# Gated layer: squares split in two parts on GpSimd, their sums over a head by two f32r products in place of one in fp32

**Profiler page.** The page is one execution under the profiler, slowest core; times in us unless marked ns, Lnnn a source line. Parts: engine busy times, 40 slices in busy tenths (PEclk is TensorE's granted clock), DMA queues, the critical chain, the costliest instruction groups (busy, mean ns, idle before and its releaser), DMA issues.

```text
span 2394.2 us, 35168 instructions
## 1 busy us (share of the span) xinstructions
PE 2098.2 (88%) x13686; PEld 1626.9 (68%) x13686; DVE 1364.5 (57%) x2731; ACT 1036.9 (43%) x1835; POOL 800.3 (33%) x1019
## 2 busy tenths in 40 slices
PE   4688898795899999999999999688888878889987
PEld 4655565575788888878788888466666557666655
DVE  4477655355566666665657575545555525656543
ACT  2323333351455555555555555343444434334332
POOL 5539993373133324332324243470000333000001
PEclk9876888795999999999999999899898979999878
DMA  2000000110111112121212021120000100000000
GB/s 96 28 1 2 1 2 1 38 45 32 29 53 45 62 36 62 45 62 36 63 36 71 29 78 32 44 64 8 2 2 1 54 22 23 2 1 2 2 1 36
DMA packets 40436, 74.68 MB, mean 31 GB/s; under 512 B 4912, under 2 KB 5552, under 8 KB 40272
## 3 DMA queue, kind: packets, MB, share of 16 engines
q1 hardware_dynamic: 29248, 54.01, 6.8%
q10 hardware_dynamic: 10544, 17.83, 2.9%
q0 software_dynamic: 480, 0.60, 0.1%
HBM read 69.80 MB, written 2.23 MB: 30 GB/s over the span
## 4 chain that ended last, share of the span: by engine, by line
PE 69%; DVE 14%; POOL 5%; issue 5%; ACT 5%; DMA 2%; ACTq 1%; SPq 0%; DVEq 0%; POOLq 0%
PE PS L1554 42%; PE PS L1775 4%; PE PS L1673 3%; PE PS L1887 3%; PE PS L1733 2%; PE PS L1755 2%; DVE small L1241 2%; PE PS L1831 2%; PE PS L1726 1%; ACT fa L935 1%; PE PS L1751 1%; PE PS L1894 1%; PE PS L1897 1%; PE PS L1895 1%; DVE fa L1439 1%
## 5 line engine op out<-in xcount | busy, mean ns | idle before, releaser
L1554 PE MATMUL PS<-wC,xT 128*128 128x256 f32 (+3 forms) x1968 | 326.8, 322 | 17.7 <-DVE xT L1334 4.5
L1554 PEld LDWEIGHTS PS<-wC,xT 128*128 128x128 f32 x1968 | 282.2, 200 | 50.0 <-ACT fa L952 6.8
L1241 DVE TENSOR_REDUCE small<-PS 128x3 f32<-128x384 f32 (+1 forms) x384 | 213.4, 598 | 150.7 <-PE PS L1733 149.3
L935 ACT ACTIVATE fa<-PS 128x384 f32<-128x384 f32 (+1 forms) x384 | 180.7, 524 | 258.0 <-PE PS L1758 257.8
L613 POOL CAST wC<-stage 128x512 fp32r<-128x512 f32 x110 | 70.0, 636 | 498.0 <-PE PS L1554 388.5
L1554 PE MATMUL PS<-xT,wC 128*128 128x256 f32 x1728 | 229.5, 292 | 1.9 <-DMA scratch_G<-fa 1.9
L1554 PE MATMUL PS<-rt,wC 128*128 128x256 f32 x1728 | 228.3, 291 | 0.0
L1554 PEld LDWEIGHTS PS<-xT,wC 128*128 128x128 f32 x1728 | 214.4, 193 | 16.7 <-issue 13.1
L1554 PEld LDWEIGHTS PS<-rt,wC 128*128 128x128 f32 x1728 | 212.5, 191 | 15.3 <-issue 15.3
L1554 PE MATMUL PS<-wC 128*128 128x512 f32 x768 | 191.7, 406 | 22.8 <-POOL wC L783 22.8
L1554 PEld LDWEIGHTS PS<-wC 128*128 128x128 f32 x768 | 144.7, 189 | 70.1 <-issue 41.1
(11 more groups left out here) (265 smaller groups left out, 4028.1 us busy)
## 6 DMA issues: line engine op xcount, KB each, us to landing
fa<-scratch_G ACTq DMA_DIRECT2D x66, 256.0 KB, 4.2
stage<-in_w_l1a_q SPq DMA_DIRECT2D x36, 256.0 KB, 3.0
stage<-in_w_l1a_g SPq DMA_DIRECT2D x36, 256.0 KB, 3.1
stage<-in_w_l1a_o SPq DMA_DIRECT2D x32, 256.0 KB, 2.7
stage<-in_w_l1a_kv SPq DMA_DIRECT2D x18, 256.0 KB, 2.9
stage<-in_w_l2a SPq DMA_DIRECT2D x12, 256.0 KB, 2.6
stage<-in_w_l3a SPq DMA_DIRECT2D x12, 256.0 KB, 2.6
x<-in_x SPq DMA_DIRECT2D x4, 512.0 KB, 8.7
```

The lines of the kernel that those rows point to most:

```text
L935: E.sig(act.activation(V.pt[:, 2 * (i % 2) + j, 0:cols], PS[:, j, 0:cols], ACT.Exp, scale=c["scale"]), "pt")
L1241: E.sig(dve.tensor_reduce(nm[:, o_ % 2, 0:n, h:h + 1].rearrange("p t h -> p (t h)"), PS[:, 2 + j, 0:384 if c["causal"] else 512].rearrange ...
L1554: ins = pe.matmul(dst, a, b_, start=(i == 0), stop=(i == len(terms) - 1), skip_group_check=True)
```

**Timings so far.**

- time, median of 3 runs: 2383.16 us (2381.11 to 2386.9)
- profiled execution, own time: 2396.15 us
- its span in the trace: 2394.2 us, mean granted clock 0.909
- PE busy: 2098.2 us (88%)
- DVE busy: 1364.5 us (57%)
- ACT busy: 1036.9 us (43%)
- POOL busy: 800.3 us (33%)
- chain that ended last: PE 69%, DVE 14%, POOL 5%, issue 5%, ACT 5%, DMA 2%
- 975 to 1087 us, one group of four steps: PE busy 110.45 of 112.00 us, POOL 38.09 us, clock 1.00

**Reference program.**

```python
scores = jnp.einsum('bhnid,bhnjd->bhnij', qc, kc)
y_intra = jnp.einsum('bhnij,bhnjd->bhnid', scores * decay, xc)
...
y = (y_intra + y_inter).reshape(B, H, L, D).transpose(0, 2, 1, 3)
rms = jnp.sqrt(jnp.mean(jnp.square(y), axis=-1, keepdims=True) + RMS_EPS)
y = y / rms * gnorm_w
gate = (hidden_states @ Wg.T).reshape(B, L, H, D)
y = y * (gate * jax.nn.sigmoid(gate))
return y.reshape(B, L, H * D) @ Wo.T
```

**Modification.** After ScalarE has squared a half of the outputs, GpSimd casts it to f32r (`sqh`) and subtracts to get the rest (`sql`); TensorE then adds two f32r products with a matrix of ones in f32r, in place of one fp32 product. Both parts lie in a region of `wA` that held the two LoRA matrices of a later layer, so their chunks are loaded and split behind the gated layer. In GpSimd's order, `squares` stands behind `main` and ahead of `tail`, in the first step of a group ahead of `main`. The last gate chunk of GpSimd's (8 in the first group, 12 later) is split behind the squares of the group's last step. In a group's last step, one of the two query chunks (at + 2) is split behind `tail` and no longer ahead of it. VectorE's order is as before.

```diff
@@ views
+        sqh, sql = wA[:, 4096:5120], wA[:, 5120:6144]
+        onesr = mrow[:, 0:P]
@@ chunks, in the order of their loads
-            "l2f": chunks_of("w_l2f", w2f) + chunks_of("la_l2f", wla) + chunks_of("lb_l2f", wlb),
+            "l2f": chunks_of("w_l2f", w2f),
             "next": group_chunks(1)[:10],
             "loop": group_chunks(0),
             "b2f": bias_chunks("b_l2f", bias_l2f),
+            "lora": chunks_of("la_l2f", wla) + chunks_of("lb_l2f", wlb),
@@ GpSimd
+            E.link(pool.tensor_copy(onesr, ones))
+
+            def squares(step):
+
+                E.to(L, step)
+                for c in range(TT):
+                    at = slice(c * 512, (c + 1) * 512)
+                    E.need("sq", c + 1)
+                    E.link(pool.tensor_copy(sqh[:, at], lsq[:, at]))
+                    E.sig(pool.tensor_tensor(sql[:, at], lsq[:, at], f32(sqh[:, at]), ALU.subtract), "ql")
...
+            def last_gate(i):
+
+                group_split(E, pool, i, 8 if i is None else 12)
+
...
                 at = 0 if i is None else 4
                 for b in range(BATCH):
+                    if b == 0 and i is not None:
+                        squares(g * BATCH - 1)
+                        last_gate(i - 1 if i else None)
                     main(b)
+                    if b:
+                        squares(g * BATCH + (b - 1))
                     if b == BATCH - 1:
-                        nextw(b, at, at + 4, "pq", 1)
+                        nextw(b, at, at + 2, "pq", 1)
                     if b or i is not None:
                         tail(g * BATCH + (b - 1))
+                    if b == BATCH - 1:
+                        nextw(b, at + 2, at + 4, "pq", 1)
                     if b == 0 and i is not None:
                         nextw(-1, 0, 4, "out", 2)
                 nextw(3, at + 4, at + 6, "pk", 1)
-                nextw(3, at + 6, at + 10, "pg", 1)
+                nextw(3, at + 6, at + 8, "pg", 1)
...
+            squares(GROUPS * BATCH - 1)
+            last_gate(GROUPS - 2)
             tail(GROUPS * BATCH - 1)
             newton(5, 0)
             straight("b2f")
             E.need_layer("res", 4)
+            straight("lora")
@@ TensorE, norms
                     for c in range(TT):
-                        E.need("sq", c + 1)
-                        E.sig(pe.matmul(PS[:, 3 + c, :], ones, lsq[:, c * 512:(c + 1) * 512], start=True, stop=True), "pss")
+                        E.need("ql", c + 1)
+                        E.sig(product(PS[:, 3 + c, :], [(onesr, v[:, c * 512:(c + 1) * 512]) for v in (sqh, sql)]), "pss")
```

More of the change, by code:

```diff
@@ L89, in _incs @@
     for n, k in (("pq", 1), ("pk", 1), ("pg", 1), ("rq", 1), ("rk", 1), ("dex", 2), ("dsel", 1), ("ps", 3), ("mm", 3),
-                 ("py", 2), ("ge", 2), ("gl", 1), ("ge1", 1), ("gt", 2), ("sq", 2), ("pss", 2), ("lnb", 2), ("rs", 2), ("tt", 1), ("ff", 2),
+                 ("py", 2), ("ge", 2), ("gl", 1), ("ge1", 1), ("gt", 2), ("sq", 2), ("ql", 2), ("pss", 2), ("lnb", 2), ("rs", 2), ("tt", 1), ("ff", 2),
                  ("fh", 2), ("fl", 2)):
@@ L595, in build @@
         assert first["loop"] % 2 == 0 and NG % 2 == 0
-        WREADY = {1: "l0a", 3: "b1f", 6: "b2f", 7: "l2a", 9: "l3f", 10: "l3a"}
+        WREADY = {1: "l0a", 3: "b1f", 6: "lora", 7: "l2a", 9: "l3f", 10: "l3a"}
         LOADS_L2A = (0, 3, 5, 7, 9, 11, 13, 16)
```

**Outcome.** Slower: a run takes 3.4% more time than it did.

The changed kernel takes 2484.88 us in the median of four runs (2453.04 to 2491.33), against 2385.03 us for the kernel before beside it: slower by about 100 us, where 42 us were forecast, and all four runs lie outside the stated range. Two of the four (2490.38 and 2491.33 us) count as slow, being over 1.5% above the shortest, and the ratio of 1.0336 (interval 1.0231 to 1.0441), some 80 us, is that of the other two. The runs differ by up to 38 us among themselves, and the profiled one (2490.38 us, span 2488.1 us) is one of the two longest.

A forecast was written before the change was run, and what follows sets the result against it. The prediction took TensorE to bound the gated layer, busy in 110.45 of a group's 112 us. Its terms, -19 + 28 + 32 - 4 + 5 = +42 us, gave 2424 us, range 2392 to 2446.

The forecast's parts named there:

- an undisturbed step gains 0.8 us: Gated layer, steps where the squares come in time: f32r products take about 0.8 us off; 24 steps gain 19 us.
- TensorE goes on 4 us later than before: Second step of a group: squares follow GpSimd's output chunk and mask; some 4 us late, seven times, 28 us.
- the second query chunk behind the tail: Group's last step: later key/value loads delay VectorE's score products; about 4 us, eight times, 32 us.
- The half microsecond a group: Group's last step: a stall from two splits ahead of the tail goes; 4 us back.
- The end of the layer and the LoRA chunks: Last step shows its 4 us of GpSimd work openly; LoRA chunks behind the layer may cost 1 or 2 us; +5.
- The sum of +42 us: Whole kernel: -19 + 28 + 32 - 4 + 5 = +42 us, predicted as 2424 us.
- The strongest way to the other side: Gated layer: slack meets both waits, each step gains 0.8 us, about 2360 us; chance of over 0.3% faster 0.13.

**Why the forecast had the right sign and too small a size.**

The kernel became slower by about 100 us (2385.03 to 2484.88, medians). Between the two profiled executions it is 93.9 us, 88.5 of them in the gated layer (932.1 to 1020.6 us). The main cause: the changed order on GpSimd makes TensorE wait in two of four steps, and its clock falls to half behind those waits. With GpSimd's order mended in both places, all its added work kept, the kernel took 2393.47 us beside 2392.22 of the kernel before, and the layer 928.1 us. With the waits left as they are and filled with products that nothing uses, the clock stayed at 1.00 and the layer took 976.3 us: 44 of the 88.5 us are waits and what else the order costs, and 44 are the lower clock. That is for the profiled execution, one of the two longest; by the total times the clock's part is 13 us in the shortest of the four runs and 40 to 52 in the others.

1. *Four f32r products take 1.0 us in place of 1.9, and an undisturbed step gains 0.8 us.* Right: the four take 1.10 us, and such a step went from 28.0 to 27.2 us. The forecast gave this gain to 24 steps; only the 16 without a new wait have it, since a step that waits ends when what it waits for comes. That was 19 us in the sum and about 10 measured.

2. *In a group's second step GpSimd splits an output chunk and masks ahead of the squares, and TensorE goes on 4 us later than before.* Right in mechanism, and roughly in size. TensorE waited 3.5 to 4.0 us, and with these waits filled and the clock at 1.00 the steps took 31.1 us in place of 28.0: 3.1 us a step, 22 us over seven groups, where 28 were forecast. With the squares moved ahead of the chunk and the mask, the second steps of seven groups fell from 248.9 to 190.4 us.

3. *In a group's last step the second query chunk behind the tail holds back the load of a key and value chunk, which VectorE splits ahead of its score products.* Right. VectorE's wait for that chunk grew from 1.83 to 7.79 us, and TensorE waited 4.6 to 4.9 us for the products. With the query chunk ahead of the tail again, the wait was gone and the layer 45.9 us shorter, 24.7 of them in the last steps of groups 1 to 7. The half microsecond a group that the forecast took off for one split less showed: the wait for the tail went from 1.3 to 1.6 down to 0.9 to 1.0 us. With the waits filled, the last steps of all eight groups were 31 us longer than before, against 28 (32 less 4) in the forecast.

4. *The end of the layer and the LoRA chunks cost 5 us.* The end took 30.8 us in place of 27.2, 28.9 with the waits in the steps ahead of it filled. TensorE waited up to 7.1 us for a normalization behind the layer where it had waited 2.5, since GpSimd splits the LoRA chunks first, but all that lies behind the layer took 858.5 against 857.6 us, so that cost isn't told from the spread.

5. *The sum of +42 us.* This is the step that failed: it priced each wait at its own length, and the slow stretch behind it at nothing (2383.16 us and 42 are 2425 us; the forecast said 2424). The granted clock was 1.00 in the first 2.8 us of idling of a second step, 0.62 in the next 2.9 us and 0.50 in the 7.7 us of full work behind it; 24 products that take 2.79 us took 5.21 there. In the profiled execution this came to 44 us: 31 us in the second steps of groups 1 to 7 (248.9 us against 217.6 with the waits filled), 10 us in their last steps (244.8 against 235.0), and some 3 us in the first group and at the end. Without it the layer is 44 us longer than before, close to the +42 of the forecast, and that closeness is in part luck: the gain was put 8 us too high, the second steps 6 us too high, the last steps 3 us too low and the end 2 to 3 us too high. The trace of the kernel before gave cause to ask: the clock was 1.00 in the groups, and behind the one long wait, at the end of the layer, the 24 output products took 7.33 us in place of 5.71. What a wait of 4 us would do was not in it, as its waits in the groups were of 1.3 to 1.7 us, and the clock fell behind none of them.

```profile
1523.91 7.33 PE L1554 MATMUL PS<-wC 128*128 128x512 f32 x24 [10.81 <-POOL wC L783]
```

The Trainium skill has this as a pattern (TensorE: Matmul & The Clock Gate, Part 1, "HAM oscillation — how this bites in real kernels"): a wait that returns in every tile lets the clock fall every time, so that the transition is paid once for each tile. The trace agrees for the two long waits, behind which the clock fell in each of the seven second steps and the eight last steps. How soon it came back differed: in four of the seven second steps the 48 gate products took 7.7 to 7.9 us, and in the other three they took 5.97 us again.

The strongest way to the other side, that both waits are met by slack and the kernel takes 2360 us, didn't happen, and wouldn't have with both waits taken away: the layer was then only 4.0 us shorter than before. The last step of a group is set by GpSimd's tail: TensorE's output products began 15.7 to 16.1 us after the start of the sums, with f32r sums as with fp32 ones, since the tail comes behind two query chunks that GpSimd takes up when the query products end. TensorE got there 0.8 us sooner and only waited longer, 2.1 to 2.4 in place of 1.3 to 1.7 us. Behind the longer wait the clock fell in five of eight groups, and such a step took 31.1 to 31.6 us in place of 29.7, about twice what the f32r products save in a step. With fp32 sums in the same order the last steps of seven groups took 208.2 us, with f32r sums 216.1.

What stays open: what else than its length decides whether a wait of about 2 us brings the clock down (in the same run it fell behind 2.12 us, and behind one wait of 2.44 us but not behind another), and how soon it comes back. The runs of the changed kernel lie between 2453 and 2491 us, and the clock of the runs goes with it (0.904 for the shortest, 0.888 for the two longest).

**What to carry to other kernels.**

In a stage where TensorE is nearly always busy at the full clock, a new wait of a few microseconds can cost more than its length: price it with the stretch at half clock behind it, and if it can't be removed, fill it. When work moves from TensorE to an engine with an order of its own, go through that order step by step, the odd steps above all: what stands ahead of the new work, and which transfers wait for what now stands behind it. A saving on TensorE ahead of a point where it already waits is worth nothing, and can cost.

**What the runs showed of the hardware that was not expected.**

- The lower clock about doubled the cost of a wait: in the profiled execution 26 us of waits in seven second steps came with 31 us of slow products.
- In a stage at granted clock 1.00, the clock fell behind each of 15 waits of 3.5 to 4.9 us (the shortest of them in two parts), behind five of eight of 2.1 to 2.4 us (with the order mended in both places), and behind none of the 1.3 to 1.7 us that TensorE waited in the groups of the kernel before.
- 249 products that nothing uses, put into idle stretches of TensorE, made the layer 44.3 us shorter than in the profiled execution without them (1020.6 to 976.3 us).
- A faster instruction made steps longer: f32r sums in place of fp32 took the last steps of seven groups from 208.2 to 216.1 us, by way of a wait longer by 0.7 us in the mean and of the clock.
